# A gated cross-attention and mixture-of-experts block: the order of the probabilities' transposes in the cross stage

### What is the reference?

```python
# x: (4, 1024, 256), ctx: (4, 77, 256); 16 heads of 16
q_s = split_heads(layernorm(x) @ wq.T + bq)
k_s = split_heads(ctx @ wk.T + bk)
v_s = split_heads(ctx @ wv.T + bv)
score = where(mask == 0, -10000.0, einsum('bhqd,bhkd->bhqk', q_s, k_s) * HEAD ** -0.5)
attn = softmax(score)
out = merge_heads(einsum('bhqk,bhkd->bhqd', attn, v_s)) @ wo.T + bo
x = x + tanh(g_xattn[0]) * out
# then: layernorm, gate logits, the two best of 8 experts and their ranks
```

### What was edited?

The three groups of transposes are split into two pieces, the first two groups and the last one, on TensorE and in ScalarE's copies. TensorE's step now opens with the first two groups and the queries; the attention product and the transpose of the attention result follow, and then the last group. ScalarE copies the first two groups right behind the exponent, then takes the queries' high half, then that of the attention result, then the last group. Tiles, lags, buffers and semaphores stay as they are.

```diff
-            def turn_probs(t):
-                i = t.slot % 2
+            def turn_probs_first(t):
                 pe.wait_ge(q.probs_ready, t.count)
-                for group in range(3):
+                turn_probs(t, range(2))
+
+            def turn_probs_rest(t):
+                turn_probs(t, range(2, 3))
+
+            def turn_probs(t, parts):
+                i = t.slot % 2
+                for group in parts:
 
                     if group == 0 and t.after(1):
                         pe.wait_ge(q.pT_ready, t.index * 3)
...
             def body(at):
-                run(at, (11, attend), (12, turn_att), (7, queries), (5, turn_xn), (10, turn_probs),
-                    (13, project), (18, gate_logits), (8, score), (19, ranks), (16, turn_xn1))
+                run(at, (10, turn_probs_first), (7, queries), (11, attend), (12, turn_att),
+                    (10, turn_probs_rest), (5, turn_xn), (13, project), (18, gate_logits), (8, score),
+                    (19, ranks), (16, turn_xn1))
...
-            def copy_probsT(t):
-                i = t.slot % 2
+            def copy_probsT_first(t):
                 if t.after(2):
                     act.wait_ge(q.pv_done, t.before(2))
-                for group in range(3):
+                copy_probsT(t, range(2))
+
+            def copy_probsT_rest(t):
+                copy_probsT(t, range(2, 3))
+
+            def copy_probsT(t, parts):
+                i = t.slot % 2
+                for group in parts:
...
             def body(at):
-                run(at, (10, exponent), (12, att_hi), (7, q_hi), (5, xn_hi), (10, copy_probsT),
-                    (3, normalise_x), (16, copy_xn1T), (18, gap_exponent), (14, normalise_x1))
+                run(at, (10, exponent), (10, copy_probsT_first), (7, q_hi), (12, att_hi), (10, copy_probsT_rest),
+                    (5, xn_hi), (3, normalise_x), (16, copy_xn1T), (18, gap_exponent), (14, normalise_x1))
```

More of the change, by code:

```diff
@@ L641, in turn_xn1 @@
                 turn(xn1[:, t.slot, :], q.xn1T_done)
-            def turn_probs(t):
+            def turn_probs_first(t):
+                pe.wait_ge(q.probs_ready, t.count)
+                turn_probs(t, range(2))
+            def turn_probs_rest(t):
+                turn_probs(t, range(2, 3))
+            def turn_probs(t, parts):
                 i = t.slot % 2
-                pe.wait_ge(q.probs_ready, t.count)
-                for group in range(3):
+                for group in parts:
                     if group == 0 and t.after(1):
```

### Where does the old version spend its time?

One profiled execution on the slowest core, in us unless ns is written; L12 is line 12 of the kernel. 1 busy time (PEld: TensorE's weight loads), 2 busy tenths in 40 slices (PEclk: granted clock), 3 DMA queues, 4 the chain that ended last, 5 costly groups with the idle time before them and its releaser, 6 DMA issues. The chain is left out here.

```text
span 1678.0 us, 29853 instructions
## 1 busy us (share of the span) xinstructions
PE 1388.8 (83%) x8304; PEld 1223.2 (73%) x8305; DVE 896.0 (53%) x2317; ACT 630.0 (38%) x1320; POOL 550.5 (33%) x915
## 2 busy tenths in 40 slices
PE   1699999971299939999999982898888897499998
PEld 1699989861288828888888861787777786488887
DVE  3577677751345452222222223476757664488787
ACT  0355455530233343232323221344434443444443
POOL 1466677764400021111111105665646431000000
PEclk7799899985599969999999995599989999799999
DMA  3112222220663111111111113112212101312120
GB/s 85 49 54 78 62 63 62 61 62 19 251 213 100 63 38 48 50 50 50 45 49 50 51 45 95 41 55 58 60 58 60 43 26 45 107 46 70 48 66 26
DMA packets 115446, 109.20 MB, mean 65 GB/s; under 512 B 30512, under 2 KB 102765, under 8 KB 115341
## 3 DMA queue, kind: packets, MB, share of 16 engines
q1 hardware_dynamic: 103261, 77.40, 15.3%
q0 software_dynamic: 12080, 30.59, 5.9%
HBM read 68.66 MB, written 38.97 MB: 64 GB/s over the span
## 5 line engine op out<-in xcount | busy, mean ns | idle before, releaser
L1341 POOL DMA_INDIRECT expert_x<-xn_scratch,expert_ids x72 | 71.1, 988 | 450.5 <-DMA expert_ids<-table_scratch 204.5
L1393 PE MATMUL expert_y_ps<-expert_w,expert_gatedT 128*128 x576 | 136.3, 380 | 1.0 <-DVE expert_y L1461 1.0
L123 PE MATMUL expert_h_ps<-expert_w_hi,expert_xT 128*128 x288 | 120.7, 419 | 0.0
L2377 DVE SCALAR_TENSOR_TENSOR dense_acc<-dense_y_ps,kept_gates,dense_acc 128x256 f32<-128x256 f32 x256 | 106.0, 476 | 20.8 <-PE dense_y_ps L125 20.3
L1465 DVE TENSOR_TENSOR expert_xT<-expert_x_ps,expert_xT 128x256 fp32r<-128x256 f32 x72 | 30.6, 425 | 159.2 <-ACT expert_xT L1423 159.2
L125 PE MATMUL expert_h_ps<-expert_w_hi,expert_xT 128*128 x288 | 114.2, 396 | 0.0
L124 PE MATMUL expert_h_ps<-expert_w_lo,expert_xT 128*128 x288 | 114.1, 396 | 0.0
L1393 PEld LDWEIGHTS expert_y_ps<-expert_w,expert_gatedT 128*128 128x128 f32 x576 | 103.8, 190 | 12.5 <-issue 1.4
L1454 DVE TENSOR_TENSOR expert_gated<-expert_h_ps,expert_act_h 128x512 f32<-128x512 f32 x72 | 49.8, 692 | 115.6 <-PE expert_h_ps L125 115.6
L123 PE MATMUL shared_h_ps<-shared_xT,shared_w 128*128 128x512 f32 x128 | 51.0, 399 | 56.2 <-DVE shared_xT L1225 56.2
L559 POOL TENSOR_TENSOR cross_shifted<-cross_masked,cross_rowmax 128x1232 f32<-128x1232 f32 x32 | 72.1, 2252 | 57.5 <-DVE cross_rowmax L908 57.3
(11 more groups left out here) (299 smaller groups left out, 4335.7 us busy)
## 6 DMA issues: line engine op xcount, KB each, us to landing
y_scratch<-expert_y SPq DMA_DIRECT2D x72, 128.0 KB, 1.9
expert_w_lo<-in_L_ffn_ew POOLq DMA_DIRECT2D x16, 512.0 KB
cross_x<-in_x SPq DMA_DIRECT2D x32, 128.0 KB, 2.2
cross_x_again<-in_x SPq DMA_DIRECT2D x32, 128.0 KB, 2.1
x_scratch<-cross_x SPq DMA_DIRECT2D x32, 128.0 KB, 1.7
xn_scratch<-cross_xn SPq DMA_DIRECT2D x32, 128.0 KB, 2.8
xn1T_scratch<-cross_xn1T SPq DMA_DIRECT2D x32, 128.0 KB, 2.7
shared_xT<-xn1T_scratch SPq DMA_DIRECT2D x8, 512.0 KB, 3.9
```

The source lines that it names most:

```text
L123: pe.matmul(out, left[0], right[0], start=start, stop=False, skip_group_check=True)
L1341: pool.indirect_dma_start(out=x[:, i, :], out_offset=None, in_=k.xn[:, :], in_offset=bass.IndirectOffsetOnAxis(ap=ids[:, i:i + 1], axis=0) ...
L1393: mm = pe.matmul(y_ps[:, i, 0:D], gatedT[:, i, c * P:(c + 1) * P], w3[:, bass.ds(expert * (H0 // P * D) + c * D, D)], start=(c == 0), stop ...
L2377: ins = dve.scalar_tensor_tensor(out=acc[:, g, j, :], in0=y_ps[:, j, 0:D], scalar=k.gates[:, bass.ds(tile(t, j) * X + e, 1)], in1=so_far, ...
```

### What were the times without the change?

| what | before |
|---|---|
| time, median of 3 | 1694.27 us (1686.53 to 1698.29) |
| span of the profiled execution | 1678.0 us |
| TensorE matmul busy, whole span | 1388.8 us (83%) |
| ScalarE busy, whole span | 630.0 us (38%) |
| VectorE busy, whole span | 896.0 us (53%) |
| probabilities' transposes (L653) | 320, 50.0 us busy, 12.4 us of TensorE idle before them |
| their copies (L796) | 96, 47.5 us busy, mean 534 ns |
| exponents (L786) | 32, 40.3 us busy, mean 1261 ns |

### Faster or slower?

Change in run time: +16.7%.

| what | before | after |
|---|---|---|
| time, median of 4 | 1691.12 us (1686.53 to 1698.29) | 1969.63 us (1961.55 to 1974.73) |
| ratio after/before | 1 | 1.1672, 95% interval 1.1614 to 1.1731 |
| span of the profiled execution | 1678.0 us | 1968.3 us |
| first to last transpose of probabilities | 71.0 to 355.8 us | 70.9 to 635.5 us |

The kernel is 278.5 us slower. The last row holds nearly all of it: in the two profiled executions that stretch of the cross stage grew by 279.8 us, and the whole span by 290.3 us.

What follows compares the result with a forecast made beforehand. The prediction took TensorE to set the cross stage's step of about 9.5 us. From 1694 us it added 135 us of waits and 105 us of lower clock, 1934 us, and predicted 1930 us, range 1820 to 2050.

Steps and rivals of the forecast that it cites:

- That the exponent comes open: Head of TensorE's cross-stage step: transposes needing ScalarE's exponent now open it, so TensorE stands still about 2.4 us a step.
- That the chain from the attention result over VectorE to the projection comes open: Later in the cross-stage step: about 3 us of chain loses the queries and eight transposes covering it; about 2.2 us open.
- Waits alone: Cross stage at unchanged clock: two opened waits less 0.4 us given back, 4.2 us a step, 135 us over 32 steps.
- The clock: Cross-stage matmuls: two gaps in every step lower the granted clock, adding 3.3 us a step, about 105 us.
- low for somewhat under half of the work: Share of a step's some 8.4 us of matmul work assumed to run at 1.2 GHz, giving 3.3 us a step.
- With the clock low throughout about 2080 us: Upper case: all cross-stage matmul work, some 8.4 us a step, doubles at 1.2 GHz; kernel about 2080 us.
- The middle value of 1930 us: Predicted time of the whole changed kernel, rounded from 1934 us, with 1820 to 2050 us as the range.
- The way to no loss: ScalarE a step ahead, exponent ready at step's opening, only 12 us of waits go: 1682 us; faster 0.02, within 1% 0.03.
- What the change was after: Cross stage: the wait between second and last transposes of the probabilities, 0.36 us in one step, 12.4 us over 32 tiles.

### Why was the prediction right, and which terms were off?

The main cause of the measured slowdown of 278.5 us: the attention product was moved from the head of TensorE's step to behind the transposes that need the exponent. ScalarE can start that exponent only after a copy that waits for the last transpose of TensorE's previous step, so TensorE stands still 2.2 us a step; together with two gaps (0.57 and 1.17 us) behind VectorE's chain of attention result, row maxima and queries this drops the granted clock in the cross stage from 0.95 to 0.56 on average. With the attention product alone put back the changed kernel took 1813.8 us instead of 1969.6 us; with the exponent issued one lag earlier instead, ahead of that copy, it took 1812.6 us (one execution each). So 156 us, with what the clock gives back, hang on this one placement.

- **That the exponent comes open, about 2.4 us a step: right.** With transposes that nobody reads put into TensorE's three gaps, which held the clock at 1.00, the transposes that need the exponent started 2.37 us after the step opened. It did not count in all 32 steps: in the first ones that move probabilities, the copy of the older tile is not there yet. TensorE waited 28 times for the exponent, from the eighth of these steps on each time.
- **That the chain from the attention result over VectorE to the projection comes open, about 2.2 us a step: right.** In the changed kernel TensorE waits 0.57 us for the attention result's low half and 1.17 us for the queries' low half, with the clock low. With the exponent issued earlier these two gaps fell at the high clock and were 0.87 and 1.45 us, 2.3 us together. Taking the queries' low half first on VectorE gave 36 us back (1933.3 us).
- **Waits alone, 4.2 us in each of 32 steps, predicted at 135 us: measured 111 us.** With the gaps filled the kernel took 1800.1 us against 1689.4 us. First to last transpose of the probabilities took 399.3 us instead of 284.8 us, 3.7 us for each of the 31 steps between them. In the middle of the stage the size was right: 13.4 us a step, against 8.9 us in the steps that the kernel before ran at the full clock, is 4.5 us. The sum was too large because it took 32 such steps; the first ones lost less (7.8 us against 7.2 us in the first). Also, four steps of the kernel before took 12.1 to 13.0 us, with the clock at 0.50 from 178 to 186 us and from 224 to 228 us, and no such step is left in the filled kernel. By an estimate from these four steps this hides some 14 us of the waits' cost in the 111 us.
- **The clock, predicted at 105 us: mis-sized, it was 170 us** (1969.6 less 1800.1). The part that was off is "low for somewhat under half of the work". The clock was 0.78 between 80 and 120 us and 0.65 between 120 and 200 us, but from 200 us on windows of 80 us show 0.50 to 0.52: it was low for nearly all of the work there and came up only for some 4 us at a time (around 210, 292 and 370 us). That the clock falls, and that matmuls then take nearly twice as long, was right: 20 matmuls of the attention product took 4.42 us instead of 2.32 us.
- **"With the clock low throughout about 2080 us" was too high.** From its own terms, 8.4 us in each of 32 steps, it would even be 2098 us. The clock was low nearly throughout and the time is 1970 us. At half clock a middle step took 20.5 us, against 13.4 us with the fillers: 7.1 us more, not 8.4 us. The gaps shrank from about 4.7 us at the full clock (2.37, 0.87 and 1.45 us) to 3.9 us, as VectorE's and ScalarE's unchanged work ran beside slower matmuls. The first steps were partly at the high clock, and the average over 31 steps is 18.2 us.
- **The middle value of 1930 us owes its closeness to luck in part.** The two size errors pull against each other (24 us too much for the waits, 65 us too little for the clock), so it is only 40 us off.
- **The way to no loss, ScalarE a step ahead of TensorE: did not happen.** The copy's wait for TensorE's last transpose (6.56 us in one step) ties ScalarE to the end of each step. Even with that gap removed by an earlier exponent, the kernel took 1812.6 us.
- **What the change was after was worth nothing.** The prediction put 12.4 us on the transposes' wait for the copies; 11.1 us of that was this wait and 1.3 us a wait for an exponent. With the split alone and the order of the kernel before, the time ratio was 0.9998 (0.9956 to 1.0041): the 11.1 us moved to the projection, 12.2 us, which needs VectorE's result at the same moment.

What is argued and not separated by a run: how the 111 us of pure waits divide between head and chain, as the two were only taken away with the clock free to move. Nor is the rest of the loss taken apart. With the attention product alone put back the kernel was still 121 us slower than the kernel before; with the early exponent and the queries' low half first it was 88 us slower (1777.7 us), with waits left for the attention result, the exponent and the attention product's bank, and a clock of 0.82. No run puts all of TensorE's old order back under ScalarE's new one. That ScalarE's order did not delay the chain is read from the trace of the changed kernel alone: its copy of the attention result started 0.09 us after the transposes ended.

### What carries over to other kernels?

Before moving work to the head of an engine's step, ask when its input is made in that same step and what work covered that time until now: a wait that the profile does not show (here 2.4 us of exponent behind 2.3 us of attention product) can be the larger one. A wait of 0.36 us with another chain ending at the same moment is worth nothing when removed, so read the next releaser too. And price new TensorE gaps with the clock: put matmuls that nobody reads in the gaps, and the difference (here 170 of 280 us) is what the clock takes.

### What did the hardware show?

Gaps far shorter than the busy stretches between them kept the clock at half nearly all the time; with the gaps filled it was 1.00. In the changed kernel TensorE was busy 80% of the time (63.9 of 80 us) and still was granted 0.52:

```profile
280.00:360.00 80.00, 63.90 (x279) 58.45 (x279) 30.18 (x95) 21.98 (x45) 30.27 (x43) 0.52 0.11 33
```

In steady steps, gaps of 2.20, 0.57 and 1.17 us went with 0.52; gaps of 0.87 and 1.45 us (exponent issued earlier) with 0.76; gaps of 0.87 and 0.85 us (queries' low half first as well) with 0.83 to 0.91; gaps of 0.24, 0.43 and 0.58 us (the gaps filled with transposes that nobody reads) with 1.00. The Trainium skill, "TensorE: Matmul & The Clock Gate", section "A second HAM failure mode: psum-queue depth-cycling", tells of a bf16 kernel whose matmul groups have frequent short idle between them, at which the clock swings between its two levels. The traces agree, with 0.66 to 0.83 in windows of 10 us between 118 and 158 us of the changed kernel; later in the same stage it hardly swings, with 0.93 between 208 and 212 us and then 0.50 in every 4 us until 288 us.

At half clock the same matmuls take longer and the step reaches 20.5 us, while the gaps shrink little: 2.20 us at the head, with 2.37 us at the full clock. The surprise was that adding 960 matmuls made a kernel 8.6% faster (1800.1 against 1969.6 us), with no wait taken away.
